# Graph network kernel: value tile 2 of the next graph made inside the aggregation

## The chip, the cores and the metric

The kernel runs on one core of a Trainium2 chip. The metric is the device time of one execution in microseconds; less is better. A core has four computing engines, each with its own instruction stream that is carried out in the order written: TensorE (PE) for matrix products and transposes, VectorE (DVE), ScalarE (ACT) and GpSimd (POOL). SyncE (SP) only starts transfers. Engines wait for each other through semaphores that are written by hand in this kernel.

## The reference

The input `x` holds 16 graphs of 512 nodes with 384 features, and `adj` holds for each graph a 512 x 512 matrix of edges. Two layers are computed, each with a residual:

```
h = max(layernorm(x), 0)
q, k, v = h@Wq+bq, h@Wk+bk, h@Wv+bv          # 6 heads of 64
x = x + softmax(q k^T/8 masked by adj) v @ Wf + bf

h = max(layernorm(x), 0)
f = h @ W                                    # 12 heads of 32
e[n,m] = leaky(src(tanh f)[n] + dst(tanh f)[m]), masked by adj
o = elu(softmax(e) f + b)
g = sigmoid(h @ H_w.T + H_b)
x = x + g*o + (1-g)*h
```

All of it is in float32.

## The kernel before, in words

The graphs are worked through one after the other (loop in lines 1462 to 1464), and 512 nodes are four tiles of 128. One turn of the loop is `layer2(b)`, the second layer of graph b, and then `attention(b + 1)`, the first layer of the next graph. Each of the engines has its own functions of these two names, with its own hand-written order. The work of the two layers is woven together: while `layer2(b)` runs, the queries, the values and the first scores of graph b + 1 are made (the argument `more` says that there is a next graph).

A product of float32 quality is made from three products of split operands (`three`, line 1206): a tile of values (`values`, line 1245) is nine matmuls of 128 x 384 into one bank of PSUM, and ACT copies it to `v_tok` (`value`, line 619). Six banks, `work0`, `work1` and `score0` to `score3`, are shared by many users. `HOME` (line 44) gives each user its bank, and the lists `LAYER2` (line 86) and `attention_order` give the order in which the users of one bank follow each other; from them `place` works out the semaphore counts that a fill and a drain wait for. Value tile 2, query 2, two gate tiles and final tile 1 live in `work1`.

The aggregation of `layer2` has 12 steps n (`STEPS`): three groups of four heads, each over four tiles of neighbours. In a step DVE makes the masked edge weights of three heads (`edges`, line 913). ACT makes the fourth head's maxima in two passes (`last_maxima`, line 658), and POOL multiplies them with the adjacency (`last_edge`, line 506). PE then sums the four heads' messages and denominators (`aggregate`, line 1331). The edge weights have three sets of buffers, so DVE's and POOL's step n waits until PE's step n - 3 is done. After a group of four steps ACT copies its sums (`sums_copy`, line 684); ACT does that for group 1 behind its maxima of step 9.

Behind step 10 PE makes the scores of the next graph's first pair of heads for tile 0 (`scores`, line 1248), then step 11, scores of tile 1, the transposes of final tile 0 (`turn_sums`, line 1358), scores of tile 2, value tile 2, scores of tile 3, value tile 3, the transposes of final tiles 1 to 3, and the scores of the second pair's tile 0. For each tile of scores DVE takes two row maxima with the mask (`maxima`, line 864), ACT two exponentials with row sums (`exps`, line 623), DVE the reciprocal of the row sums (`inverse`, line 880), and POOL multiplies the probabilities with it (`normalise`, line 465). The attention starts with the transposes of these probabilities (`turn_probs`, line 1270). In this stretch DVE also makes the reciprocal of the denominators (`inverse_den`, line 957) and divides the sums (`divide`, line 962).

ACT's order in the same stretch is: exponentials of tile 0, sums copy of group 2, exponentials of tile 1, copy of value tile 2, exponentials of tiles 2 and 3, copy of value tile 3.

Of the kernel before, what the change touches and what calls it, by code (L numbers as in the profile page):

```python
# [68 lines left out]
def both(name, p, t):  # L69
    return [(name, p, t, 0), (name, p, t, 1)]  # L70


def attention_order():
    order = []
    for p in range(NSTEP):
        for c in range(TT):
            order += both("turn", p, c)
            for tile in S_AFTER.get((p, c), ()):
# [7 lines left out]
LAYER2 = ([("out", t) for t in range(TT)]  # L86
          + [("norm2", 0), ("q", 0), ("norm2", 1), ("norm2", 2), ("norm2", 3), ("q", 1),
             ("feat", 0), ("feat", 1), ("feat", 2), ("feat", 3),
             ("gate", 0), ("gate", 1), ("v", 0), ("top", 0), ("gate", 2), ("gate", 3), ("v", 1), ("q", 2), ("num", 1)]
          + both("s", 0, 0) + both("s", 0, 1) + [("fin", 0)] + both("s", 0, 2) + [("v", 2)] + both("s", 0, 3)  # L90
          + [("v", 3), ("fin", 1), ("fin", 2), ("fin", 3)] + both("s", 1, 0))
START_UP = ([("norm1", t) for t in range(TT)]
            + [("k", 0), ("q", 0), ("k", 1), ("q", 1), ("k", 2), ("q", 2), ("v", 0), ("v", 1), ("v", 2), ("v", 3)]
# [32 lines left out]
def build(nc, x, adj, wq, wk, wv, wf, w1, hw, bc, bf, hb, b1, wsd, ident, pick_in, out):  # L126
    with ExitStack() as ctx:  # L127
# [56 lines left out]
        def view(start_kb, *shape):  # L184
            n = int(np.prod(shape))
            v = arena[:, int(start_kb * KB):int(start_kb * KB) + n]
            if len(shape) == 1:
                return v
            names_ = "abc"[:len(shape)]
            return v.rearrange("p (%s) -> p %s" % (" ".join(names_), " ".join(names_)),  # L190
                               **{c: s for c, s in zip(names_, shape)})
# [11 lines left out]
        gate = view(8, TT, D)  # L203
# [105 lines left out]
        def edge_at(n, j):  # L309

            return spare[j] if n % 3 == 2 else edge[:, n % 3 * HG + j]
# [4 lines left out]
        def bank_of(g, *name):  # L316
            return shared[HOME[name]]
# [4 lines left out]
        def mark_drained(ins, g, *name):  # L322
            ins.then_inc(drained_sem[HOME[name]], 1)

        def filled(eng, g, *name):
            bank, before = place(g, *name)
            eng.wait_ge(filled_sem[bank], before + 1)
# [265 lines left out]
        def _(act):  # L593
# [25 lines left out]
            def value(g, t):  # L619
                filled(act, g, "v", t)  # L620
                mark_drained(nc.scalar.activation(v_tok[:, t], bank_of(g, "v", t)[:, 0:D], ACT.Copy), g, "v", t)
# [111 lines left out]
            def layer2(b, more):  # L733
                norm2(b, 0)
                norm2(b, 1)
                norm2(b, 2)
                norm2(b, 3)
                turned_high(b, 1, 0)
                turned_high(b, 1, 1)
                turned_high(b, 1, 2)  # L740
                turned_high(b, 1, 3)
                if more:
                    qk_hi_copy(b + 1, 0, "q")
                    qk_hi_copy(b + 1, 1, "q")

                for t in range(TT):
                    filled(act, b, "feat", t)
                    dst = th[:, t] if t < TT - 1 else acc[0][:, 0:D]
                    nc.scalar.activation(dst, bank_of(b, "feat", t)[:, 0:D], ACT.Tanh).then_inc(th_ready, 1)  # L749

                if more:
                    value(b + 1, 0)
                act.wait_ge(logits_used, b + 1)
                nc.scalar.activation(r_rows[0:NH1], x_rows, ACT.Exp, scale=1.0 - LEAKY)
                nc.scalar.activation(r_full, x_rows, ACT.Exp, scale=1.0 - LEAKY).then_inc(rows_ready, 1)
                drained(act, b, "top", 0)
                nc.scalar.activation(uqT[:, :, 0:NH1], dd, ACT.Exp)
                nc.scalar.activation(uqT[:, :, NH1:NDOT], dd, ACT.Exp, scale=LEAKY - 1.0).then_inc(uq_ready, 1)  # L758
                act.wait_ge(uq_ready, b + 1)
                nc.scalar.activation(nqT[:], uqT[:, :, NH1:NDOT], ACT.Copy, scale=-1.0).then_inc(nq_ready, 1)  # L760
                tanh_gate(b, 0)

                for n in range(STEPS):
                    last_maxima(b, n)
                    if TT - 1 <= n < 2 * TT - 1:
                        bank_adj(b, n - TT + 1)
                    if more and n == 1:
                        value(b + 1, 1)
                    if n in TANH_AT:
                        tanh_gate(b, TANH_AT[n])  # L770
                    if more and n == 4:
                        qk_hi_copy(b + 1, 2, "q")
                    if n % TT == 1 and n > 1:
                        sums_copy(b, n // TT - 1)
                if more:
                    exps(b + 1, 0, 0)
                sums_copy(b, NG - 1)
                if more:
                    exps(b + 1, 0, 1)
                    value(b + 1, 2)  # L780
                    exps(b + 1, 0, 2)
                    exps(b + 1, 0, 3)
                    value(b + 1, 3)
                    pT_copy(b + 1, 0, 0)
                    exps(b + 1, 1, 0)
# [417 lines left out]
        def _(pe):  # L1203
# [41 lines left out]
            def values(g, t):  # L1245
                by_node(g, "v", hT_hi[0], hT_lo[0], "wv", t)
# [84 lines left out]
            def aggregate(b, n):  # L1331
                g, c = n // TT, n % TT
                pe.wait_ge(edge_ready, START + b * STEPS * (HG - 1) + (n + 1) * (HG - 1))
                pe.wait_ge(last_edge_ready, START + b * STEPS + n + 1)
                if g == 0:
                    pe.wait_ge(hu_ready, b * TT + c + 1)
                if n == 0:
                    pe.wait_ge(ctx_ready, (b + 1) * NPAIR)

                num = bank_of(b, "num", 1) if g == 1 else acc[0]  # L1340
                if c == 0 and g == 1:
                    bank_free(pe, b, "num", 1)
                if c == 0 and g == 2:
                    pe.wait_ge(num_drained, START + b * 2 + 1)
                for j in range(HG):
                    f = (g * HG + j) * DH1
                    ins = nc.tensor.matmul(num[j * DH1:(j + 1) * DH1], h_tok[:, c, f:f + DH1],  # L1347
                                           edge_at(n, j), start=(c == 0), stop=(c == TT - 1),
                                           skip_group_check=True)
                if g == 1 and c == TT - 1:  # L1350
                    mark_full(ins, b, "num", 1)
                for j in range(HG):
                    ins = nc.tensor.matmul(acc[1][j * DH1:j * DH1 + NG], u_den[:, c, g, j],  # L1353
                                           edge_at(n, j), start=(n == 0),
                                           stop=(n == STEPS - 1), skip_group_check=True)
                ins.then_inc(agg_done, 1)
# [39 lines left out]
            def layer2(b, more):  # L1396
                pe.wait_ge(ctx_ready, (b + 1) * NPAIR)
                for t in range(TT):
                    by_node(b, "out", ctx_hi, ctx_lo, "wf", t)
                turn_norm(b, 1, 0)  # L1400
                if more:
                    query_key(b + 1, 0, "q")
                turn_norm(b, 1, 1)
                turn_norm(b, 1, 2)
                turn_norm(b, 1, 3)
                if more:
                    query_key(b + 1, 1, "q")

                hT_ready(b, 1)
                for t in range(TT):  # L1410
                    by_node(b, "feat", hT_hi[1], hT_lo[1], "w1", t)
                gate_product(b, 0)
                gate_product(b, 1)
                if more:
                    values(b + 1, 0)
                turn_dots(b)
                gate_product(b, 2)
                spread_top(b)
                gate_product(b, 3)
                pe.wait_ge(rlo_ready, b + 1)  # L1420
                for j in SPREADS:
                    spread(b, j)
                if more:
                    values(b + 1, 1)

                for n in range(STEPS):
                    if more and n == STEPS - 1:
                        scores(b + 1, 0, 0)
                    aggregate(b, n)
                    if more and n == 1:  # L1430
                        query_key(b + 1, 2, "q")
                if more:
                    scores(b + 1, 0, 1)
                turn_sums(b, 0)
                if more:
                    scores(b + 1, 0, 2)
                    values(b + 1, 2)
                    scores(b + 1, 0, 3)
                    values(b + 1, 3)
                turn_sums(b, 1)  # L1440
                turn_sums(b, 2)
                turn_sums(b, 3)
                if more:
                    scores(b + 1, 1, 0)
# [63 lines left out]
```

## Time and profile before

| | |
|---|---|
| median of 3 runs | 1693.16 us (1692.92 to 1693.3) |
| profiled execution | 1694.49 us |
| its span in the profile | 1692.7 us |
| mean granted clock of TensorE | 0.989 |
| share of 16 DMA engines' span, main queue | 16.2% |
| matmuls | 12064 |

The span is the time from the first to the last instruction that the profiler recorded, and the profiled execution's own time is a little longer. The granted clock is a share of full speed. Busy time counts only computing instructions; matmuls overlap, and their ends are modelled, so PE's real pace is read from the distance between starts. A line of the timeline merges like instructions in a row: its start, its length, the engine, the line of the code, the operation with what it writes and reads, the number of instructions, and in brackets the idle time of the engine just before it with what ended it.

### The profile page before, as it was taken

To read this page: it belongs to the slowest core of one execution; us is meant where nothing else is said; L and a number is where in the kernel's file an instruction comes from. 1 tells how busy PE (TensorE), PEld (TensorE's weight loads), DVE (VectorE), ACT (ScalarE), POOL (GpSimd) and SP (SyncE) were. 2 spreads that over 40 slices of the span, in tenths; PEclk is the share of its full clock that TensorE was granted. 3 is DMA by queue.
4 is the path that set the end of the run, shared out by engine and by line. 5 is a ranking of instruction groups with operands and counts; after the bars stand their busy time and mean duration, and the time that the engine had idled before them with its cause. 6 is when DMAs were issued, how large, how long until landed. Compare 5 with 4: busy or idle time off the path is not lost. (4 is left out here: it accounts for less than half of the span.)

```text
span 1692.7 us, 34107 instructions
## 1 busy us (share of the span) xinstructions
PE 1582.0 (93%) x12064; PEld 985.6 (58%) x12064; DVE 1420.8 (84%) x3258; ACT 1036.0 (61%) x2135; POOL 1161.7 (69%) x1398
## 2 busy tenths in 40 slices
PE   6799999999999999999999999999999999999975
PEld 4474746747465574655747466584655747466461
DVE  4778898888989879898888989889898888988867
ACT  2647566574766747567574766747567574766634
POOL 3547677676767768677677766768677677766756
PEclk9899999999999999999999999999999999999998
DMA  6010210302122030210302112030210302102011
GB/s 186 20 70 2 76 51 21 106 2 76 51 51 76 1 105 21 76 51 16 112 1 76 51 48 79 2 97 30 76 51 11 116 2 76 51 26 82 1 49 52
DMA packets 77815, 90.76 MB, mean 54 GB/s; under 512 B 37840, under 2 KB 73296, under 8 KB 73552
## 3 DMA queue, kind: packets, MB, share of 16 engines
q1 hardware_dynamic: 77648, 88.59, 16.2%
q8 instruction: 98, 1.61, 0.4%
q14 instruction: 69, 0.57, 0.1%
HBM read 67.33 MB, written 12.85 MB: 47 GB/s over the span
## 5 line engine op out<-in xcount | busy, mean ns | idle before, releaser
L470 POOL TENSOR_SCALAR arena<-arena,rinv 128x512 f32<-128x512 f32 x384 | 283.0, 753 | 173.7 <-DVE rinv L882 173.7
L635 ACT ACTIVATE arena<-sm,nmax 128x512 f32<-128x512 f32 x384 | 273.3, 714 | 95.8 <-DVE nmax L876 95.7
L876 DVE CUSTOM_DVE_ANT_0 sm<-score,mask 128x512 f32<-128x512 f32 x384 | 247.6, 686 | 49.8 <-PE score L1265 47.9
L513 POOL TENSOR_TENSOR arena<-arena,adjT 128x512 f32<-128x512 f32 x192 | 223.7, 1169 | 84.4 <-ACT arena L672 79.6
L1353 PE MATMUL acc<-arena,u_den 128*3 128x512 f32 x1536 | 201.7, 594 | 0.0
L1298 PE MATMUL acc<-arena,v_tok 128*64 128x512 f32 x768 | 194.7, 611 | 0.8 <-ACT arena L641 0.8
L1281 PEld LDWEIGHTS work<-ident_f,arena 64*128 64x128 f32 x2560 | 100.3, 140 | 107.2 <-DVE arena L886 55.5
L1347 PE MATMUL acc<-arena 128*32 128x512 f32 x1024 | 136.9, 606 | 21.6 <-DVE arena L929 20.0
L477 POOL TENSOR_TENSOR rstd<-var,mhalf 128x1 f32<-128x1 f32 x128 | 68.9, 551 | 119.9 <-DVE var L838 119.9
L672 ACT ACTIVATE arena<-arena,uqT 128x512 f32<-128x512 f32 x192 | 138.8, 723 | 6.3
L886 DVE COPY arena<-work 128x512 f32<-128x512 f32 x160 | 109.5, 684 | 35.2 <-PE work L1281 33.9
L641 ACT ACTIVATE arena<-work 128x512 f32<-128x512 f32 x160 | 94.7, 592 | 70.1 <-PE work L1281 68.4
L1281 PE MATMUL work<-ident_f,arena 64*128 64x64 f32 x2560 | 119.6, 229 | 12.7 <-POOL arena L470 11.1
L929 DVE SCALAR_TENSOR_TENSOR arena<-arena,uqT,score 128x512 f32<-128x512 f32 x192 | 128.8, 734 | 0.3 <-PE acc L1353 0.3
L929 DVE SCALAR_TENSOR_TENSOR arena<-score,uqT,adjT 128x512 f32<-128x512 f32 x192 | 127.6, 734 | 0.0
L929 DVE SCALAR_TENSOR_TENSOR arena<-sm,uqT,score 128x512 f32<-128x512 f32 x192 | 127.6, 733 | 0.0
L1353 PEld LDWEIGHTS acc<-arena,u_den 128*3 128x3 f32 x1536 | 42.6, 86 | 118.4 <-issue 118.4
L503 POOL TENSOR_TENSOR arena<-arena,uqT 128x384 f32<-128x384 f32 x64 | 56.3, 890 | 79.5 <-ACT uqT L758 79.5
L603 ACT ACTIVATE hn<-xres,shift,rstd 128x384 f32<-128x384 f32 x64 | 45.3, 709 | 103.6 <-DVE shift L843 103.6
L1265 PE MATMUL score<-qk_hi 64*128 64x512 f32 x384 | 95.8, 488 | 10.4 <-DVE nmax L876 7.1
L495 POOL TENSOR_TENSOR arena<-arena,wsd_f 128x768 f32<-128x768 f32 x48 | 88.2, 1866 | 22.2 <-ACT arena L749 22.2
L1347 PEld LDWEIGHTS acc<-arena 128*32 128x32 f32 x1024 | 22.9, 108 | 105.8 <-DVE arena L929 93.9
(186 smaller groups left out, 4299.2 us busy)
## 6 DMA issues: line engine op xcount, KB each, us to landing
arena<-r_scratch SPq DMA_DIRECT2D x16, 1024.0 KB, 4.6
sm<-r_scratch SPq DMA_DIRECT2D x16, 1024.0 KB, 6.7
x_in<-in_x SPq DMA_DIRECT2D x16, 768.0 KB, 4.5
xb<-in_x SPq DMA_DIRECT2D x16, 768.0 KB, 4.6
out_x<-xres SPq DMA_DIRECT2D x64, 192.0 KB, 1.9
adj_u<-in_adj SPq DMA_DIRECT2D x16, 256.0 KB, 2.9
adjT<-adj_b SPq DMA_TRANSPOSE x64, 2.5
arena<-in_wk SPq DMA_DIRECT2D x1, 576.0 KB, 6.6
```

Source lines behind the costliest of these rows:

```text
L470: nc.gpsimd.tensor_scalar(pr, pr, rinv[:, p, t, i:i + 1], 1.0, ALU.mult, ALU.mult).then_inc(probs_ready, 1)
L513: nc.gpsimd.tensor_tensor(edge_at(n, HG - 1), t_ring[:, n % 2], adjT[:, n % TT], ALU.mult).then_inc(last_edge_ready, 1)
L635: nc.scalar.activation(probs[p % 2 * 2 + i][:, t], sm[:, n % NSM], ACT.Exp, scale=-1.0, bias=nmax[:, p, t, i:i + 1], accum_out=rsum[:, p, ...
L672: nc.scalar.activation(t_ring[:, n % 2], t_ring[:, n % 2], ACT.Identity, bias=uqT[:, c, NH1 + h:NH1 + h + 1]).then_inc(max_ready, 1)
L876: mark_drained(nc.vector.tensor_tensor_reduce(sm[:, n % NSM], bank_of(g, "s", p, t, i)[:], mask[:, t], 1.0, 3.0e38, ALU.add, ALU.min, nmax ...
L886: mark_drained(nc.vector.tensor_copy(pT_half[p, c][:, :, 0], bank_of(b, "turn", p, c, 0).rearrange("p (a n) -> p a n", n=DH0)), b, "turn", ...
L929: nc.vector.scalar_tensor_tensor(out=edge_at(n, j), in0=spread_at(g, j), scalar=uqT[:, c, q:q + 1], in1=adjT[:, c] if g == 0 else adj_bank(c),
L1265: ins = nc.tensor.matmul(bank_of(g, "s", p, t, i)[:], l[rows, 0, p, q], r[rows, 1, p], start=(n == 0), stop=(n == len(terms) - 1))
L1281: ins = nc.tensor.transpose(bank_of(b, "turn", p, c, half)[:, at:at + DH0], probs[p % 2 * 2 + i][rows, t, c * P:(c + 1) * P], ident_f[rows ...
L1298: ins = nc.tensor.matmul(acc[p % 2][i * DH0:(i + 1) * DH0], v_tok[:, c, f:f + DH0], pT[p, c][:, i], start=(c == 0), stop=(c == TT - 1))
L1347: ins = nc.tensor.matmul(num[j * DH1:(j + 1) * DH1], h_tok[:, c, f:f + DH1], edge_at(n, j), start=(c == 0), stop=(c == TT - 1), skip_group ...
L1353: ins = nc.tensor.matmul(acc[1][j * DH1:j * DH1 + NG], u_den[:, c, g, j], edge_at(n, j), start=(n == 0), stop=(n == STEPS - 1), skip_group ...
```

## The change

Value tile 2 of the next graph is made by PE directly behind aggregation step 7, and no longer between the scores of tiles 2 and 3. ACT copies it behind its maxima of step 9 and ahead of the sums copy of group 1, and no longer between the exponentials of tiles 1 and 2. The list of bank users is changed to match.

```diff
@@ LAYER2 @@
-             ("gate", 0), ("gate", 1), ("v", 0), ("top", 0), ("gate", 2), ("gate", 3), ("v", 1), ("q", 2), ("num", 1)]
-          + both("s", 0, 0) + both("s", 0, 1) + [("fin", 0)] + both("s", 0, 2) + [("v", 2)] + both("s", 0, 3)
+             ("gate", 0), ("gate", 1), ("v", 0), ("top", 0), ("gate", 2), ("gate", 3), ("v", 1), ("q", 2), ("num", 1), ("v", 2)]
+          + both("s", 0, 0) + both("s", 0, 1) + [("fin", 0)] + both("s", 0, 2) + both("s", 0, 3)
@@ ACT, layer2 @@
                     if more and n == 1:
                         value(b + 1, 1)
+                    if more and n == 9:
+                        value(b + 1, 2)
...
                 if more:
                     exps(b + 1, 0, 1)
-                    value(b + 1, 2)
                     exps(b + 1, 0, 2)
@@ PE, layer2 @@
                     aggregate(b, n)
+                    if more and n == 7:
+                        values(b + 1, 2)
...
                     scores(b + 1, 0, 2)
-                    values(b + 1, 2)
                     scores(b + 1, 0, 3)
```

## Rows read from the trace of the kernel before

**Rows 1.** The page: busy us of each engine, share of the span, instructions.

```profile
PE 1582.0 (93%) x12064; PEld 985.6 (58%) x12064; DVE 1420.8 (84%) x3258; ACT 1036.0 (61%) x2135; POOL 1161.7 (69%) x1398
```

**Rows 2.** Stretches: length, busy us of each engine, granted clock, DMA share, GB/s.

```profile
core 0: us, PE busy (x) PEld busy (x) DVE busy (x) ACT busy (x) POOL busy (x), PEclk, DMA share, GB/s
...
956.00:960.00 4.00, 4.00 (x36) 0.82 (x32) 4.00 (x8) 3.26 (x5) 3.87 (x6) 1.00 0.00 0
```

**Rows 3.** Timeline of PE, aggregation steps 7 to 11 and the scores behind.

```profile
954.44 1.06 PE L1347 MATMUL work<-arena 128*32 128x512 f32 x8 [0.32 <-POOL arena L513]
...
956.35 1.06 PE L1347 MATMUL acc<-arena 128*32 128x512 f32 x8
...
958.13 1.06 PE L1347 MATMUL acc<-arena 128*32 128x512 f32 x8
...
960.11 1.06 PE L1347 MATMUL acc<-arena 128*32 128x512 f32 x8
...
961.96 0.49 PE L1265 MATMUL score<-qk_hi 64*128 64x512 f32 x2
...
962.86 1.06 PE L1347 MATMUL acc<-arena 128*32 128x512 f32 x8
...
964.71 0.50 PE L1265 MATMUL score<-qk_hi 64*128 64x512 f32 x2
...
965.88 0.55 PE L1366 MATMUL work<-ident_f,arena 128*128 128x128 f32 x3 [0.21 <-ACT arena L689]
...
967.36 0.44 PE L1209 MATMUL work<-wv_hi,hT_hi 128*128 128x384 f32 x1
...
969.12 0.51 PE L1265 MATMUL score<-qk_hi 64*128 64x512 f32 x2
...
970.03 0.45 PE L1209 MATMUL work<-wv_hi,hT_hi 128*128 128x384 f32 x1
...
971.70 0.49 PE L1366 MATMUL work<-ident_f,arena 128*128 128x128 f32 x3
```

**Rows 4.** Timeline of DVE: edges of steps 8 to 11, then maxima and reciprocals.

```profile
954.05 7.97 DVE L929 SCALAR_TENSOR_TENSOR arena<-sm,uqT,score 128x512 f32<-128x512 f32 x12
...
965.88 0.69 DVE L876 CUSTOM_DVE_ANT_0 sm<-score,mask 128x512 f32<-128x512 f32 x1 [0.35 <-PE score L1265]
...
967.91 0.68 DVE L876 CUSTOM_DVE_ANT_0 sm<-score,mask 128x512 f32<-128x512 f32 x1
...
969.13 0.16 DVE L882 RECIPROCAL rinv<-rsum 128x2 f32<-128x2 f32 x1
970.31 0.69 DVE L876 CUSTOM_DVE_ANT_0 sm<-score,mask 128x512 f32<-128x512 f32 x1 [1.02 <-PE score L1265]
...
972.33 0.23 DVE L959 RECIPROCAL rden<-work 128x12 f32<-128x12 f32 x1 [0.64 <-PE work L1367]
...
973.07 0.16 DVE L882 RECIPROCAL rinv<-rsum 128x2 f32<-128x2 f32 x1
...
974.60 0.68 DVE L876 CUSTOM_DVE_ANT_0 sm<-score,mask 128x512 f32<-128x512 f32 x1
```

**Rows 5.** Timeline of ACT: sums copy, value copy, exponentials of tiles 2 and 3.

```profile
956.42 0.60 ACT L687 ACTIVATE arena<-work 128x512 f32<-128x512 f32 x1 [0.61 <-PE acc L1353]
...
969.23 0.49 ACT L621 ACTIVATE v_tok<-work 128x384 f32<-128x384 f32 x1 [1.09 <-PE work L1209]
969.62 0.72 ACT L635 ACTIVATE arena<-sm,nmax 128x512 f32<-128x512 f32 x1
...
971.04 0.72 ACT L635 ACTIVATE arena<-sm,nmax 128x512 f32<-128x512 f32 x1
...
972.38 0.19 ACT L635 ACTIVATION_READ_ACCUMULATOR arena<-sm,nmax 128x1 f32 x1
```

**Rows 6.** Timeline of POOL: product of step 10, and two normalisations behind it.

```profile
958.47 1.17 POOL L513 TENSOR_TENSOR arena<-arena,adjT 128x512 f32<-128x512 f32 x1
...
967.48 1.38 POOL L470 TENSOR_SCALAR arena<-arena,rinv 128x512 f32<-128x512 f32 x2
...
973.43 1.38 POOL L470 TENSOR_SCALAR arena<-arena,rinv 128x512 f32<-128x512 f32 x2 [0.17 <-DVE rinv L882]
```

## The prediction

> **What bounds the kernel now.** I read the page first: the busy line [rows 1] has TensorE (PE) at 93%, VectorE (DVE) at 84%, POOL at 69%, ScalarE (ACT) at 61%. The span holds one pattern sixteen times, so a share of the whole says little. Next came the stretches: in 956 to 960 us of one graph, late in its aggregation, DVE is busy 4.00 of 4.00 us and PE shows 4.00 too, at a granted clock of 1.00, its 2.4 GHz level [rows 2]. The clock is therefore no term. Matmuls overlap in the trace, so PE's real gaps are read from the distances between its starts. That is the third view, the timeline of PE, DVE, ACT and POOL over 954 to 975 us [rows 3 to 6]. Three other graphs show the same waits in the same places, so one graph stands for all.
>
> The reader is to see two regimes there. Up to 962.02 us DVE makes the edges back to back: 12 in 7.97 us, 1.99 us for a step of three [rows 4]. Steps 9 and 10 of PE start at 958.13 and 960.11, 0.07 us behind the third edge of their step [rows 3, 4]; 0.07 us is my hand-over between engines from here on. After 962 us PE sets the pace, and DVE waits for it twice: 1.02 us before the fourth maxima at 970.31, and 0.64 us before the reciprocal at 972.33 [rows 4]. The end of the whole, a loop of graphs, moves by what one graph moves, times the 15 graphs that have a successor (14 in the loop, one call behind it).
>
> **The change, part by part.** Its work is unchanged: nine matmuls and one ACT copy per graph, no DMA, nothing on SP's queue, no instruction on POOL or DVE. The bank order is unchanged as well: in work1 value tile 2 still stands behind query 2 and ahead of final tile 1, and query 2's bank is drained after edge step 5, so the bank costs nothing. Only the places differ, on PE and on ACT.
>
> *PE.* The nine matmuls take 1.76 us from their first start to the next product (967.36 to 969.12), 1.67 us where transposes follow (970.03 to 971.70) [rows 3]. Ahead of an aggregation step no such row exists. Between these ends I take 1.76, the row with large matmuls behind it. Step 7 starts at 954.44 and a step ahead of other products lasts 1.85 us (960.11 to 961.96) [rows 3]. So value tile 2 starts at 956.29, and step 8 at 958.05 instead of 956.35. Step 9 follows by 1.78 us (956.35 to 958.13) at 959.83, and PE is free for step 10 at 961.61 instead of 960.11: 1.50 of the 1.76 us are not covered by PE's gaps.
>
> *ACT.* The copy now stands ahead of the sums copy of group 1 and of the last maxima of steps 10 and 11. It can start 1.87 us after the first matmul (967.36 to 969.23) [rows 3, 5], at 958.16, and holds ACT for 0.39 us (969.23 to 969.62) [rows 5]. The sums copy goes from 956.42 to 958.55, 2.13 us later, and the maxima of step 10 behind it by as much. POOL's product of step 10 then moves from 958.47 to 960.60 and ends 1.17 us on, at 961.77 [rows 6]. With the hand-over PE's step 10 starts at 961.84, not at 961.61. So ACT's wait adds 0.23 us to PE's 1.50: 1.73 us.
>
> That ACT doesn't pass a waiting copy is in the rows: the first maximum of tile 2 ends at 968.59 (967.91 plus 0.68), yet its exponential starts at 969.62, behind the copy that had waited 1.09 us [rows 4, 5]. The Trainium skill, page "PSUM — Partial Sum Buffer", section "Engine vs sequencer instructions", says of ScalarE, VectorE and GpSimdE that their queues are strict FIFO. By that rule the 0.23 us is paid, and the trace agrees; without it the no-change case below would hold.
>
> *What is late next.* From step 10 PE runs as before: scores 0 1.85 us on, step 11 after 0.90, scores 1 after 1.85 (960.11, 961.96, 962.86, 964.71) [rows 3]; now 963.69, 964.59, 966.44. The transposes of final tile 0 came 3.92 us behind scores 0 (965.88), now 967.61. Scores 2 behind them keep their 1.48 us (to 967.36), then scores 3 start at 969.09, since tile 2 is gone; value tile 3 0.91 us later at 970.00, final tile 1 1.67 us later at 971.67 [rows 3]. It was 971.70. PE has regained all that it had lost, and nothing more: its gaps in the aggregation were filled, but the wait for POOL came instead, and the wait ahead of final tile 0 stays.
>
> DVE and ACT do not regain theirs. The maxima of scores 1 start 1.17 us after it (964.71 to 965.88), those of tile 2 2.03 us later (967.91) [rows 3, 4]; now 967.61 and 969.64. Exponentials start 0.73 us behind their maximum (970.31 to 971.04), and the four of tiles 2 and 3 take 2.95 us with the last accumulator (969.62 to 972.57) [rows 4, 5]. So: 969.64, 970.37, 973.32. Each pair of maxima with its reciprocal is 1.30 us (967.91, reciprocal at 969.13 with 0.08 us until the next), so tile 3's end by 972.24, in time for final tile 1 at 972.30; the reciprocal of row sums 3 is due 0.74 us later (972.33 to 973.07) [rows 4], at 973.04. Its operand is there only at 973.32 plus 0.07, 973.39. Before, the operand came at 972.57 and waited 0.50 us for DVE; now DVE waits. The reciprocal is 0.32 us later than its 973.07, and with it all behind it on DVE: final tiles 2 and 3 and the maxima of the next pair at 974.60 [rows 4], on which the attention's scores depend through their banks.
>
> POOL's last normalisation waits for the same reciprocal (973.43, idle 0.17) [rows 6] and moves by the same 0.32, to 973.75. Its own queue is late too: 2.13 us at 967.48, so the fourth pair can start at 969.61 plus three pairs of 1.38, 973.75. The two agree; POOL adds nothing, but has no margin left.
>
> Two covers are thin. Scores 3 need the banks of the maxima of tile 1, done at 967.61 plus 1.22, 968.83, 0.26 us ahead of 969.09. Were that cover gone, each 0.1 us would delay final tile 1 and could be hidden under the 0.32. Edges of step 11 need step 8 done: 958.05 plus about 1.98 (the sums copy started that long after step 7, 954.44 to 956.42) [rows 3, 5], 960.03, when DVE has just reached them; a few hundredths at most, before a DVE gap.
>
> Sum: 15 times 0.32 is 4.8 us on the profiled execution's 1694.49 (span 1692.7): 1699.3. The median shown is 1693.16, 1.33 us below that execution; the same 4.8 gives 1698.0.
>
> **The rivals.** *Faster:* PE alone sets the end, and DVE's 1.02 and 0.64 us of waiting for it are the evidence. Then the gain is what PE's gaps hold: 0.06 ahead of step 8 (1.91 against 1.85), 0.20 ahead of step 10 (1.98 against 1.78), 0.21 ahead of final tile 0 [rows 3]: 0.47 times 15, 7.0 us, 1686.1. It decides if the exponentials of tile 3 end before about 972.6. Against it: four exponentials in 2.95 us behind scores that start 1.5 us late at best. The Trainium skill, page "Perfetto Trace Analysis", section "Optimization Strategy", says that regimes with different most-contended engines may gain from being interleaved, and this change does that. By that rule this case would hold; the trace bears out the two regimes, but not the slack on ACT.
>
> *No change:* ACT's wait costs POOL and PE nothing, or the order holds less strictly than I read. Step 10 starts at 961.61, scores 1 at 966.21, the operand is ready at 973.16, 0.09 us behind 973.07: 1.3 us in all, 1694.5. A PE pitch shorter by 0.1 us, or an accumulator passed on sooner, brings it to zero; so would a gap of 0.3 us later in the attention that swallows the delay. I saw none in the chain of dependent scores, but each small wait there is a chance.
>
> *Slower still:* POOL without margin. If its normalisations are 0.2 us later than 973.75, the transposes of the next graph wait for them, 0.52 times 15 is 7.8 us: 1701.0.
>
> **How the numbers follow.** A measurement of this kernel can tell about 0.2%, 3.4 us, or 0.23 us per graph, from no change. The forecast, 0.32 per graph, is near that limit: 0.39, and 0.11 for the worse case. No change has 0.33, faster 0.17. That makes slower 0.50, same 0.33, faster 0.17. The forecast's own range is 1695.5 to 1700.5. The range for 8 in 10 reaches over the no-change case to most of the faster one, and to the worse one plus a microsecond: 1687 to 1702.
>
> **What would show it.** Right, step by step: in the aggregation ACT idle about 2 us ahead of the value copy, named PE; the group 1 sums copy and POOL's step 10 about 2.1 us later; a gap of about 0.2 us on PE ahead of step 10, named POOL. DVE's idle time ahead of its first maxima longer by some 1.7 us, its 1.02 us ahead of tile 3's maxima gone, and a new wait of about 0.3 us ahead of the reciprocal of row sums 3, named ACT's exponential. Wrong: step 10 starting before 961.6 in these terms, final tile 1 clearly earlier than now, that reciprocal not waiting, or the 0.3 us gone again before the next graph's aggregation.

## The result, and the profile after

The changed kernel takes 1698.14 us (median of 9 runs, 1696.36 to 1698.92), the kernel before beside it 1693.3 us (9 runs, 1692.08 to 1695.89). The ratio is 1.0025, 95% interval 1.0015 to 1.0035: slower by 4.84 us, just over what can be told from no change. The profiled execution of after took 1697.39 us, its span is 1695.6 us.

What one graph costs is read from the copy of the denominators on DVE (L1133 before, L1134 after), which every graph has once. From the copy of the first graph to that of the fifteenth the trace of before shows 1425.84 us, that of after 1430.39 us: 4.55 us more. The median of these 14 distances between copies went from 101.66 to 102.03 us. This median is called the period below; +0.37 us is the change's cost in one graph.

The page of after, the busy line and one of the costly groups, and behind them the same group in the page of before:

```profile
PE 1578.7 (93%) x12064; PEld 986.5 (58%) x12064; DVE 1421.6 (84%) x3258; ACT 1033.0 (61%) x2135; POOL 1158.7 (68%) x1398
...
L513 POOL TENSOR_TENSOR arena<-arena,adjT 128x512 f32<-128x512 f32 x192 | 223.4, 1167 | 116.5 <-ACT arena L672 113.7
```

```profile
L513 POOL TENSOR_TENSOR arena<-arena,adjT 128x512 f32<-128x512 f32 x192 | 223.7, 1169 | 84.4 <-ACT arena L672 79.6
```

No engine's busy time in [rows 1] moved by more than 3.3 us. The group shows more: POOL's idle time ahead of its products went from 84.4 to 116.5 us, nearly all of it put down to ACT.

In the graph shown, step 7 of the aggregation starts at 955.67 us, 1.23 us later than in before (954.44) [rows 3]. So 1.23 us is taken off a time of after when it is set against before. The numbers of the lines named are higher by one in after, from L780 on. The timeline of PE in after:

```profile
955.67 1.06 PE L1348 MATMUL work<-arena 128*32 128x512 f32 x8 [0.31 <-POOL arena L513]
...
957.53 0.44 PE L1210 MATMUL work<-wv_hi,hT_hi 128*128 128x384 f32 x1
...
959.29 1.06 PE L1348 MATMUL acc<-arena 128*32 128x512 f32 x8
...
961.03 1.04 PE L1348 MATMUL acc<-arena 128*32 128x512 f32 x8
...
963.13 1.07 PE L1348 MATMUL acc<-arena 128*32 128x512 f32 x8 [0.21 <-POOL arena L513]
...
967.73 0.50 PE L1266 MATMUL score<-qk_hi 64*128 64x512 f32 x2
...
968.91 0.55 PE L1367 MATMUL work<-ident_f,arena 128*128 128x128 f32 x3 [0.22 <-ACT arena L689]
...
972.94 0.49 PE L1367 MATMUL work<-ident_f,arena 128*128 128x128 f32 x3
...
975.93 0.46 PE L1282 MATMUL work<-ident_f,arena 64*128 64x64 f32 x8 [0.44 <-POOL arena L470]
976.60 0.27 PE L1282 MATMUL work<-ident_f,arena 64*128 64x64 f32 x2 [0.20 <-POOL arena L470]
```

The value tile (957.53) stands between steps 7 and 8. Ahead of step 10 there is a wait of 0.21 us for POOL that [rows 3] lacks, and the two waits in the last two lines, in the attention of the next graph, are together 0.64 us, where before has a single one of 0.21 us. That one, and the first maxima of DVE in before:

```profile
974.86 0.27 PE L1281 MATMUL work<-ident_f,arena 64*128 64x64 f32 x2 [0.21 <-POOL arena L470]
...
963.09 0.69 DVE L876 CUSTOM_DVE_ANT_0 sm<-score,mask 128x512 f32<-128x512 f32 x1 [1.07 <-PE score L1265]
```

ACT, POOL and DVE of the same graph in after:

```profile
959.39 0.49 ACT L621 ACTIVATE v_tok<-work 128x384 f32<-128x384 f32 x1 [2.36 <-PE work L1210]
959.78 0.59 ACT L687 ACTIVATE arena<-work 128x512 f32<-128x512 f32 x1
...
961.82 1.17 POOL L513 TENSOR_TENSOR arena<-arena,adjT 128x512 f32<-128x512 f32 x1 [2.25 <-ACT arena L672]
...
970.82 1.37 POOL L470 TENSOR_SCALAR arena<-arena,rinv 128x512 f32<-128x512 f32 x2
972.51 4.03 POOL L470 TENSOR_SCALAR arena<-arena,rinv 128x512 f32<-128x512 f32 x6 [0.32 <-DVE rinv L883]
...
966.12 0.69 DVE L877 CUSTOM_DVE_ANT_0 sm<-score,mask 128x512 f32<-128x512 f32 x1 [2.77 <-PE score L1266]
...
972.23 0.67 DVE L877 CUSTOM_DVE_ANT_0 sm<-score,mask 128x512 f32<-128x512 f32 x1
...
973.58 0.23 DVE L960 RECIPROCAL rden<-work 128x12 f32<-128x12 f32 x1
973.84 0.56 DVE L965 TENSOR_TENSOR arena<-work,rden 128x384 f32<-128x384 f32 x1
974.63 0.17 DVE L883 RECIPROCAL rinv<-rsum 128x2 f32<-128x2 f32 x1 [0.23 <-ACT arena L635]
...
976.16 0.68 DVE L877 CUSTOM_DVE_ANT_0 sm<-score,mask 128x512 f32<-128x512 f32 x1
...
977.38 0.69 DVE L887 COPY arena<-work 128x512 f32<-128x512 f32 x1
977.98 0.68 DVE L877 CUSTOM_DVE_ANT_0 sm<-score,mask 128x512 f32<-128x512 f32 x1
```

The reader is to see a hand-over down the engines. ACT stands 2.36 us ahead of the value copy, POOL 2.25 us ahead of its product of step 10, PE 0.21 us ahead of step 10. DVE's wait ahead of the first maxima is 2.77 us (1.07 before); in return its 1.02 us ahead of the maxima of tile 3 [rows 4] is gone (972.23 here). Then comes the new wait, 0.23 us by the label, for ACT's last exponential. The maxima of the next pair start at 976.16; less 1.23 that is 974.93, and it was 974.60 [rows 4]: 0.33 us late. Behind the reciprocal DVE runs without a gap, past these maxima to the copy at 977.38 and the next maxima at 977.98.

### The profile page after: what moved, and what is told of

It is laid out like the page before. It is cut to its first block and busy times, and to the rows that moved or that the text cites. A ratio compares the mean times of both kernels' runs of the same rounds, so it can differ in the third digit from the quotient of the medians.

```text
span 1695.6 us, 34107 instructions
## 1 busy us (share of the span) xinstructions
PE 1578.7 (93%) x12064; PEld 986.5 (58%) x12064; DVE 1421.6 (84%) x3258; ACT 1033.0 (61%) x2135; POOL 1158.7 (68%) x1398
## 5 line engine op out<-in xcount | busy, mean ns | idle before, releaser
L513 POOL TENSOR_TENSOR arena<-arena,adjT 128x512 f32<-128x512 f32 x192 | 223.4, 1167 | 116.5 <-ACT arena L672 113.7
L1299 PEld LDWEIGHTS acc<-arena,v_tok 128*64 128x64 f32 x768 | 42.3, 135 | 72.0 <-issue 50.0
```

What stands on the lines that cost most here:

```text
L513: nc.gpsimd.tensor_tensor(edge_at(n, HG - 1), t_ring[:, n % 2], adjT[:, n % TT], ALU.mult).then_inc(last_edge_ready, 1)
L1299: ins = nc.tensor.matmul(acc[p % 2][i * DH0:(i + 1) * DH0], v_tok[:, c, f:f + DH0], pT[p, c][:, i], start=(c == 0), stop=(c == TT - 1))
```

## The experiments

All times are medians, ratios are against the kernel before, run beside it on the same chip. In each, what is told of the period is to be set against 101.66 us.

**Is it ACT's wait? copy_late.** After, with ACT's copy behind everything that ACT still has to do for the aggregation. PE's order is that of after.

```diff
-                    if more and n == 9:
-                        value(b + 1, 2)
...
                 sums_copy(b, NG - 1)
                 if more:
+                    value(b + 1, 2)
                     exps(b + 1, 0, 0)
```

> TensorE as in the changed kernel (value tile 2 behind step 7), but ScalarE copies it only behind its last maxima, ahead of the exponentials of tile 0, where it has some 3.7 us of idle time. Theory (ScalarE's in-order wait for value tile 2 holds up the maxima of step 10, so POOL's product and TensorE's step 10 come about 0.3 us late, and these 0.3 us are what the reciprocal of row sums 3 is late): the gap before step 10 goes, scores 1 are 1.45 us later than in the kernel before instead of 1.79, and the time is that of the kernel before within 1 us (1693 to 1694.5, ratio 0.9995 to 1.0008). Rival (the 1.76 us by which TensorE delays the scores is the cause, whatever ScalarE does): about +4 us, 1697.3.

Measured: 1690.23 us, 0.9986 (0.9977 to 0.9995), period 101.58. The theory's side, but 2.8 us below its range. Its timeline, PE, ACT, POOL and DVE:

```profile
953.32 1.06 PE L1347 MATMUL work<-arena 128*32 128x512 f32 x8 [0.31 <-POOL arena L513]
...
958.70 1.04 PE L1347 MATMUL acc<-arena 128*32 128x512 f32 x8
...
960.41 1.04 PE L1347 MATMUL acc<-arena 128*32 128x512 f32 x8
...
964.99 0.50 PE L1265 MATMUL score<-qk_hi 64*128 64x512 f32 x2
...
958.54 0.47 ACT L621 ACTIVATE v_tok<-work 128x384 f32<-128x384 f32 x1
...
969.77 4.04 POOL L470 TENSOR_SCALAR arena<-arena,rinv 128x512 f32<-128x512 f32 x6 [0.64 <-DVE rinv L882]
...
971.88 0.17 DVE L882 RECIPROCAL rinv<-rsum 128x2 f32<-128x2 f32 x1 [0.24 <-ACT arena L635]
```

Step 10 comes 7.09 us behind step 7 (960.41 less 953.32), in after 7.46 (963.13 less 955.67): ACT's wait costs 0.37 us there. And two steps without a gap are 1.71 us apart (958.70 to 960.41), not 1.78. DVE still waits for the exponential. POOL has idle time to spare here (0.64 us against 0.32 ahead of the second pair), yet its last three pairs start 4.78 us behind scores 1 (964.99 to 969.77), as in after (967.73 to 972.51), at the reciprocal of row sums 1. That POOL's queue ran late in after therefore cost nothing in this stretch.

**A copy still later. copy_old_place.** After, with the copy between the exponentials of tiles 1 and 2, where before has it.

```diff
                     exps(b + 1, 0, 1)
+                    value(b + 1, 2)
                     exps(b + 1, 0, 2)
```

> TensorE as in the changed kernel, ScalarE's copy of value tile 2 back at its old place between the exponentials of tiles 1 and 2. Theory: same as the late copy, 1693 to 1694.5, since ScalarE idles about 0.5 us there in the changed kernel and the copy takes 0.39. Rival (TensorE's delay of the scores alone): about 1697.3. If the copy in the chain of exponentials matters after all, up to 0.39 us per graph, 1699.

Measured: 1691.8 us, 0.9992 (0.9983 to 1.0001), period 101.59. The same as copy_late, within the interval: once the copy is out of the aggregation, its exact place is worth little.

**The same wait made longer. copy_behind_8.** After, with the copy one step earlier on ACT.

```diff
-                    if more and n == 9:
+                    if more and n == 8:
                         value(b + 1, 2)
```

> The changed kernel with ScalarE's copy one step earlier, behind the maxima of step 8, so that its wait for TensorE is longer by the 1.4 us of one step's maxima and holds up the maxima of step 9 too. Theory: POOL's products of steps 9 and 10 come late, TensorE's step 10 starts about 1.35 us later than in the changed kernel, and all of it is passed on: 15 x 1.35 = 20 us, 1718. Rival (ScalarE's wait is covered, TensorE's 1.76 us are the cause): no change against the changed kernel, 1698.

Measured: 1719.11 us, 1.0151 (1.0137 to 1.0165), period 103.39. As expected. PE, ACT and POOL:

```profile
971.69 0.49 ACT L621 ACTIVATE v_tok<-work 128x384 f32<-128x384 f32 x1 [3.77 <-PE work L1210]
...
973.63 1.16 POOL L513 TENSOR_TENSOR arena<-arena,adjT 128x512 f32<-128x512 f32 x1 [3.40 <-ACT arena L672]
...
974.93 1.06 PE L1348 MATMUL acc<-arena 128*32 128x512 f32 x8 [1.42 <-POOL arena L513]
```

One step of difference in where a copy waits is worth 21 us. ACT's wait is 1.41 us longer (3.77 against 2.36), as it has one step's maxima less behind it when it comes to the copy. So the product of step 9 now comes late as well, PE waits 1.42 us for it, and scores 1 come 1.36 us later than in after, counted from the first edge of step 8 (13.82 against 12.46 us, medians of 15 graphs).

**Is it the reciprocal that waits for the exponential? recip_swapped and both_swaps.** recip_swapped lets DVE take the reciprocal of a final tile ahead of the one that waits:

```diff
+                inverse_den(b, 2)
                 inverse(b + 1, 0, 3)
-                inverse_den(b, 2)
```

> The changed kernel with one swap on VectorE: the reciprocal of the denominators of final tile 2 goes ahead of the reciprocal of row sums 3, which waited 0.23 us for its exponentials. Theory (this wait is what delays the maxima of the next pair): the wait is covered, the maxima come 0.23 us earlier, 15 x 0.23 = 3.5 us less than the changed kernel, 1694.7. Rival (POOL's queue, late by 2.1 us, sets the start of the next attention): no gain, 1698.

Measured: 1696.37 us, 1.0019 (1.001 to 1.0028), period 101.91. Of 0.37 us, 0.12 came back. In the graph of that trace which answers to the one above, the first maxima start at 965.93, 0.19 us ahead of after's, and those of the next pair at 975.71, 0.45 ahead, so 0.26 was gained there; but PE's transposes still wait for POOL (0.46 and 0.20 us), whose normalisations run on without a gap, 4.04 us for three pairs. And DVE now waits for PE behind that, one copy later:

```profile
976.92 0.69 DVE L887 COPY arena<-work 128x512 f32<-128x512 f32 x1
...
977.67 0.69 DVE L877 CUSTOM_DVE_ANT_0 sm<-score,mask 128x512 f32<-128x512 f32 x1
```

The second line starts 0.75 us behind the first, in after 0.60 (977.38 to 977.98), as PE's scores of that tile have gained nothing: they start at 976.52, which with the 0.19 us is where after has them (976.70). 0.26 less these 0.15 is the tenth of a microsecond that the period gained, so the chain through POOL ends about that much ahead of the reciprocal's. both_swaps tries to free POOL too, with the reciprocal of row sums 1 between the two maxima of tile 2:

```diff
-                    maxima(b + 1, 0, 2)
-                    inverse(b + 1, 0, 1)
+                    maxima(b + 1, 0, 2, lambda: inverse(b + 1, 0, 1))
```

> The changed kernel with the swap of recip_swapped, and besides it the reciprocal of row sums 1 put between the two maxima of tile 2, so that POOL's second normalisation starts some 0.3 us earlier. The swap alone gave 0.12 us per graph of the 0.23 that it should; its trace shows the second pair's scores waiting for POOL's last normalisation instead. Theory (wait of the reciprocal and POOL's late queue are two chains that both end at the start of the attention, a few tenths apart): with both eased the period falls by 0.2 to 0.3 us against the changed kernel, 1693.5 to 1695. Rival (POOL plays no part, the swap was just worth less): as recip_swapped, 1696.4 or more.

Measured: 1696.48 us, 1.002 (1.0011 to 1.0029), period 101.86. A miss: no gain over recip_swapped. POOL's wait moved to the reciprocal of row sums 2 (0.23 us), and its last pair starts only 0.05 us earlier behind scores 1, the 0.05 of the period. Three chains end within some tenths of each other, DVE's reciprocals, POOL's normalisations and ACT's exponentials; taking one away shows the next.

**What is the value tile worth at all? value_left_out.** Before, without the nine matmuls and the copy of value tile 2 for all graphs but the first (that part of the computation is left out, and the tile's entry in the list of bank users with it).

```diff
-                    value(b + 1, 2)
...
-                    values(b + 1, 2)
```

> The kernel before without value tile 2 of the graphs behind the first (matmuls and copy are left out, the attention uses the old tile). Theory: before_step_0 already hides the whole value tile, and the exponentials of tiles 2 and 3 set the end of the stretch, so leaving it out gains no more than before_step_0, 1675 to 1677. Rival (TensorE's 1.76 us count wherever they stand): 15 x 1.76 below the kernel before, 1667, or less.

Measured: 1671.02 us, 0.9873 (0.986 to 0.9887), period 100.23. A miss: 1.43 us a graph, more than expected, and most of the 1.76 us that the matmuls take. The stretch from scores 1 to the maxima of the next pair was 9.89 us (964.71 to 974.60 [rows 3, 4]) and is 8.43 here (951.24 to 959.67). It is 8.43 in after as well (967.73 to 976.16) and in copy_late (964.99 to 973.42): wherever the tile goes, moving it out of there is worth 1.46 us, and the exponentials set the end (each shows 0.23 or 0.24 us of waiting for them).

So a place in the aggregation can be priced by one number: the time from the first edge of step 8 to scores 1. It is 10.66 us in before (954.05 to 964.71). In after it is 12.45 (955.28 to 967.73), 1.79 more; less 1.46 that gives +0.33. In copy_late it is 12.06 (952.93 to 964.99), 1.40 more, giving -0.06. The measured periods say +0.37 and -0.08.

**Earlier places. behind_step_5 and before_step_0.** behind_step_5 is after with the nine matmuls two steps earlier on PE and the copy one step earlier on ACT.

```diff
-                    if more and n == 9:
+                    if more and n == 8:
                         value(b + 1, 2)
...
-                    if more and n == 7:
+                    if more and n == 5:
                         values(b + 1, 2)
```

> The changed kernel with TensorE's nine matmuls behind step 5 instead of step 7, and ScalarE's copy behind the maxima of step 8, when they are done. Theory: TensorE's gaps ahead of steps 6, 7, 8 and 10 take in about 1 us of the 1.76, scores 1 come about 0.75 us later than in the kernel before instead of 1.45, and the reciprocal of row sums 3 is 0.65 to 0.75 us earlier than before: 15 times that, 1682 to 1684. Rival (any place in the aggregation is worth the same as copy_late): 1690.

Measured: 1683.37 us, 0.9947 (0.9931 to 0.9962), period 101.05, as expected. First edge of step 8 to scores 1 is 11.50 us (947.29 to 958.79): 0.84 more than in before, less 1.46 is -0.62; measured -0.61.

before_step_0 is after with the tile made behind value tile 1, ahead of the first step, and copied behind ACT's maxima of step 2. Both old places go, and in the list of bank users the tile stands ahead of query 2.

```diff
+                    if more and n == 2:
+                        value(b + 1, 2)
...
                     values(b + 1, 1)
+                    values(b + 1, 2)
```

> Value tile 2 made ahead of step 0 of the aggregation, behind value tile 1, where TensorE idles 1.15 us, and copied behind ScalarE's maxima of step 2; query 2 follows it in the bank. Theory: TensorE's idle time before step 0 and at steps 6 and 7 takes in the 1.76 us, step 10 is at most 0.1 us later than in the kernel before, and the scores stretch is 1.76 us shorter on TensorE; the reciprocal of row sums 3 then waits for the exponentials and is 1.2 to 1.3 us earlier than before: 15 times that, 1674 to 1676. Rival (the value tile between the scores is hidden anyway, since exponentials and maxima set that stretch): 1690 to 1694. Rival (TensorE's time alone counts): 1667.

Measured: 1676.46 us, 0.9901 (0.9888 to 0.9915), period 100.60, as expected, and faster than both kernels of the change. The time from edge to scores 1 is that of before again, 10.66 us. But the edges from step 0 to step 8 take 17.61 us (926.62 to 944.23), in before 17.21 (936.84 to 954.05): 0.40 of 1.46 is lost there.

**Where the 0.40 went.** In before_step_0 (first two lines) and in before (last two), DVE's four small shifts for the graph after next, which stand behind the edges of step 3, and the POOL product beside them:

```profile
934.35 1.17 POOL L513 TENSOR_TENSOR arena<-arena,adjT 128x512 f32<-128x512 f32 x1 [1.14 <-ACT arena L672]
...
934.52 1.22 DVE L844 SCALAR_TENSOR_TENSOR shift<-mv,rstd 128x1 f32<-128x1 f32 x4
```

```profile
944.18 1.17 POOL L513 TENSOR_TENSOR arena<-arena,adjT 128x512 f32<-128x512 f32 x1 [0.83 <-ACT arena L672]
...
944.74 0.83 DVE L843 SCALAR_TENSOR_TENSOR shift<-mv,rstd 128x1 f32<-128x1 f32 x4
```

Four instructions on 128x1 take 1.22 and 0.83 us, and both groups end 0.2 us behind POOL's product (935.52, 945.35). Taken one by one, only the first is long, 1.01 and 0.62 us. It starts while the product runs and ends with it. Two kernels moved the shifts behind the last step, before_shifts_late from before and step_0_shifts_late from before_step_0:

```diff
-                    if more2 and n == 3:
+                    if more2 and n == STEPS - 1:
                         for t in range(TT):
                             shifts(b + 2, 0, t)
```

> The kernel before with the same move of the shifts. Theory: VectorE's edges end 0.8 us earlier, but POOL's products of steps 6 to 8 stay, so TensorE's step 10 comes only 0.3 us earlier, 15 x 0.3 = 4.5 us, 1688 to 1689. Rival (edges have slack here, the value tile between the scores hides it): 1692 to 1693.

> before_step_0 with VectorE's four small layer norm shifts of the graph after next moved from behind edge step 3 to behind edge step 11, ahead of VectorE's idle time. In before_step_0 scores 1 came 0.40 us later than in value_left_out; its trace has the shifts at 1.22 us instead of 0.83, and in both kernels they end 0.14 us after POOL's product of step 4. Theory (a short VectorE operation is held while POOL's product runs, and that lengthens the edges): 1.15 us go from VectorE's edges, TensorE then follows POOL and its own pace, step 10 comes about 0.6 us earlier, 15 x 0.6 = 9 us less than before_step_0, 1666 to 1669. Rival (ScalarE's extra copy alone makes the 0.40 us, the edges have slack): 1675 to 1677.

Measured: 1705.67 us, 1.0071 (1.0054 to 1.0088), and 1694.06 us, 1.0013 (1.0002 to 1.0025). Both missed badly: 12.5 us lost on before, 17.6 on before_step_0, where a gain was expected. The second kernel's trace, DVE and POOL, then PE and stretches of 1 to 2 us with the granted clock in the last column but two:

```profile
1063.60 1.02 DVE L844 SCALAR_TENSOR_TENSOR shift<-mv,rstd 128x1 f32<-128x1 f32 x1
...
1063.58 1.02 POOL L536 TENSOR_TENSOR xb<-xb,bias_f 128x384 f32<-128x384 f32 x1
...
1064.54 1.04 DVE L844 SCALAR_TENSOR_TENSOR shift<-mv,rstd 128x1 f32<-128x1 f32 x1
...
1064.56 1.01 POOL L536 TENSOR_TENSOR xb<-xb,bias_f 128x384 f32<-128x384 f32 x1
...
1065.50 1.04 DVE L844 SCALAR_TENSOR_TENSOR shift<-mv,rstd 128x1 f32<-128x1 f32 x1
...
1069.24 0.55 PE L1367 MATMUL work<-ident_f,arena 128*128 128x128 f32 x3 [1.97 <-ACT arena L689]
```

```profile
1069.00:1070.00 1.00, 0.76 (x6) 0.59 (x8) 0.73 (x4) 1.00 (x4) 0.53 (x2) 1.00 0.00 0
1070.00:1071.00 1.00, 1.00 (x6) 0.81 (x8) 0.72 (x2) 0.60 (x2) 1.00 (x2) 0.51 0.00 0
1071.00:1072.00 1.00, 1.00 (x8) 0.70 (x6) 0.46 (x1) 0.00 (x0) 0.23 (x1) 0.50 0.00 0
1072.00:1074.00 2.00, 2.00 (x10) 1.46 (x7) 2.00 (x8) 1.72 (x5) 0.87 (x2) 0.64 0.00 0
```

At the new place POOL runs four bias additions on end, and three shifts (in some graphs two) each last as long as one addition. The first maxima, which stand behind the shifts on DVE, come late, and ACT and PE with them. PE stands idle for 1.97 us, and here the granted clock then falls to 0.50, its 1.2 GHz level, and is back at 1.00 some 3 us later. It does not do so each time. Eleven graphs of this trace have a wait of 1.96 to 1.98 us there, and the clock fell with six of them; what tells the two kinds apart is not shown. Another graph, without a fall:

```profile
459.51 0.55 PE L1367 MATMUL work<-ident_f,arena 128*128 128x128 f32 x3 [1.97 <-ACT arena L689]
```

```profile
459.50:461.00 1.50, 1.49 (x12) 1.19 (x14) 1.19 (x5) 1.37 (x4) 1.03 (x3) 1.00 0.00 0
```

The theory had it that a shift is held by a POOL instruction beside it, and the shifts show that here too. It had not looked at what POOL does at the new place.

**The shifts where POOL is idle. step_0_shifts_between and before_shifts_between.** The shifts go between the first two edges of step 3, in POOL's 1.14 and 0.83 us of waiting for ACT (in the fences above).

```diff
                 for j in range(HG - 1):
+                    if j == 1 and between:
+                        between()
```

> The kernel before_step_0 with one more move: VectorE's four shifts of the graph after next stand between the first and second edge of step 3 instead of behind that step, so that they fall into the 1.14 us in which POOL waits for ScalarE (933.21 to 934.35) and not beside its product (934.35 to 935.52). Theory (a small VectorE instruction that runs beside a POOL product waits for that product's end): the four take some 0.35 us (four starts of about 0.08 us) instead of 1.22, the edges of step 8 start 0.85 us earlier, and 14 graphs gain 12 us: 1664.5 us (1662 to 1668). Rival 1: the 0.40 us lost against the kernel before is all that comes back, the rest being taken by TensorE: 14 times 0.40, 1671 us. Rival 2: the shifts wait for something that POOL's product only coincides with; they take 1.2 us at the new place too and the time stays at 1676.

> The kernel before with the same move alone: the four shifts between the first and second edge of step 3, where POOL waits 0.83 us for ScalarE (943.35 to 944.18). Theory: they take 0.35 us instead of 0.83; the edges behind start 0.45 to 0.5 us earlier, and 14 graphs gain 6.5 us: 1686.5 us (1685 to 1689). Rival 1: what is gained in the edges is lost at the next hand-over to TensorE: 1690 to 1693. Rival 2: the place of the shifts beside POOL's product is no cause: 1693.

Measured: 1667.22 us, 0.9848 (0.9834 to 0.9861), period 99.97; and 1688.25 us, 0.9971 (0.9959 to 0.9982), period 101.38. The theory's side for both and inside its ranges, with some three quarters of the gain that it named (9.2 of 12 us, 5.1 of 6.5). The first, DVE and POOL:

```profile
928.85 0.35 DVE L844 SCALAR_TENSOR_TENSOR shift<-mv,rstd 128x1 f32<-128x1 f32 x4
...
930.44 4.26 DVE L932 SCALAR_TENSOR_TENSOR arena<-arena,uqT,score 128x512 f32<-128x512 f32 x6
...
926.47 2.38 POOL L513 TENSOR_TENSOR arena<-arena,adjT 128x512 f32<-128x512 f32 x2
929.99 1.17 POOL L513 TENSOR_TENSOR arena<-arena,adjT 128x512 f32<-128x512 f32 x1 [1.13 <-ACT arena L672]
```

The four shifts take 0.35 us, as expected, 0.87 less than in before_step_0. The edges from step 0 to step 8 take 16.97 us for 17.61: 0.64 less, the 0.63 of the period. In before_shifts_between they take 16.88 (median of its graphs), so of the 0.40 us that before_step_0 had lost there, 0.09 are left. The missing 0.23 us is in the edges of steps 4 and 5, which take 4.26 us (4.03 in before_step_0): the first edge of step 5 starts at 932.63, and the code lets it wait for step 2 of PE, whose last matmul ends at 932.49. This kernel is 26 us faster than the kernel before, with the same instructions.

## Why the prediction came out as it did

The time was forecast at 1698.0 us, 4.8 us over before, and came out at 1698.14, 4.84 over. The path to it, in the prediction's terms (1.23 us taken off):

**PE's nine matmuls, 1.76 us.** 956.30 for 956.29; step 8 at 958.06 for 958.05; step 9 at 959.80 for 959.83. Right.

**ACT's copy and the in-order queue.** Copy at 958.16 and sums copy at 958.55, both as reckoned; POOL's product at 960.59 for 960.60, step 10 at 961.90 for 961.84, with a POOL wait of 0.21 us where about 0.2 was named. The place and the order came as forecast. But the price that was put on ACT's wait, 0.23 us, is the step that failed. copy_late shows 0.37 at step 10 and 0.45 in the period (102.03 against 101.58). The pitch of PE was taken as 1.78 us from a row in which PE waited for DVE's edges; where PE is the late one it is 1.74 in after (959.29 to 961.03) and 1.71 in copy_late, so PE alone would have been ready for step 10 at 961.54 (959.80 plus 1.74), not at 961.61. The forecast did not feel it, because step 10 hung on POOL. The no-change rival did: it was priced at +1.3 us, and copy_late, which is that case, measured 2.8 us below before. Its condition, not its sign, was weighed: ACT's wait did cost.

**The new wait, 0.32 us.** The label says 0.23, but a label counts from the end of the instruction ahead (973.84 plus 0.56), while in [rows 4] the reciprocal started 0.74 us behind the start of the one at 972.33. By starts: due at 973.58 plus 0.74, 974.32; started at 974.63, 0.31 late. The maxima of the next pair are 0.33 late, the period 0.37. Final tile 1 came as reckoned (971.71 for 971.67). That the reciprocal came within 0.01 us of its forecast (973.40 for 973.39) was luck in part: the exponentials ended 0.05 us later than reckoned (973.37 for 973.32), and the hand-over to DVE took 0.03 us, not 0.07. recip_swapped shows what this wait is worth by itself: with it eased, 0.12 of 0.37 came back, and the next chain set the end.

**POOL "adds nothing".** This step missed. Its last pair was to start at 973.75; by three pairs in 4.03 us from 972.51 on it started at about 975.20, which is 973.97, 0.22 later, because POOL first waited 0.32 us for the reciprocal of row sums 1. The sum had run three pairs on end from the first and left that wait out. It was not POOL's late queue that did this, as copy_late shows. It is the case of the rival "slower still", and PE's transposes did wait for POOL, 0.44 and 0.20 us. Yet its price did not follow: scores 1 of the next pair are late by 0.50 us (976.70 less 1.23 against 974.97), the ones behind them by 0.33 (977.61 less 1.23 against 976.05), as before had a gap ahead of these that took the rest. Of the two, reciprocal and POOL, it is the reciprocal that sets the 0.33 in after: behind it DVE has no gap, while PE stands 0.35 us for DVE's maxima ahead of the scores at 979.43. recip_swapped, where DVE is 0.26 us earlier and the period gains 0.12, shows POOL close behind.

**The faster rival** was to hold if the exponentials of tile 3 ended before about 972.6; they ended at 974.60, 973.37. It was rightly put low. Elsewhere in this kernel the same nine matmuls do gain among the aggregation's steps: 16.6 us ahead of step 0, 9.4 behind step 5, and 2.8 even behind step 7 once ACT's copy is out of the way, where after lost 4.8. The Trainium skill, page "Perfetto Trace Analysis", section "Optimization Strategy", says that interleaving regimes with different most-contended engines may improve performance. These places agree with it. The prediction had looked at PE's gaps in the four last steps, not at how far before the maxima PE can catch up.

## What to carry to other kernels

Price a moved instruction by what stands behind it on every queue that it enters, not only on the busiest engine: here the copy in ACT's queue decided between -3, +5 and +26 us while PE's order stayed the same. Of the three places on PE that were tried here, the earlier was the better each time, since the stretch has more gaps left in which to give the delay back before its end is read. And look at small instructions on DVE whose time is several times that of their like: the cause may be what POOL does beside them, and a place nearby may cost almost nothing: here one 1.3 us earlier took 0.35 us instead of 1.22.

## What the runs showed of the hardware

A DVE instruction of 0.15 us (the median of the shifts is 0.146) that reads two operands from SBUF lasted up to 1.14 us (in before_step_0) when a POOL instruction ran beside it, and ended with that. The edges, on 128x512, ran beside the same POOL products at 0.66 us from start to start; by the code one of their two tensors lies in a bank of PSUM. The Trainium skill, page "SBUF — State Buffer", section "Who interferes with whom", says that a DVE instruction with two SBUF inputs contends with a GpSimd instruction that reads SBUF, and that one with at most one such input, outside its 2-port modes, does not. These traces agree: 0.35 us for four beside an idle POOL, 0.83 and 1.22 beside part of a product, 2.0 or 3.0 beside additions on end. No run changed where the operands of one and the same instruction lie, so that it is the second SBUF operand is argued, not shown.

After 1.97 us without a matmul PE's granted clock stood at 0.51 and 0.50 in the next stretches of step_0_shifts_late shown above, while before_step_0 shows 1.00 in all of its stretches from 142 to 1600 us. A row of two score matmuls took 0.63 us at the lower level and 0.40 at the higher. What one such fall costs can be read from graphs of that trace that are alike but for it. With the wait of 1.97 us in a graph and shifts of 3.0 us in the next, the distance of two copies is 102.73 us with a fall (from 355.22) and 101.49 without (from 663.65); with shifts of 2.0 us in the next it is 101.78 (from 1067.69) and 100.50 (from 765.15). That is 1.24 and 1.28 us. Six falls make an estimate of some 7.5 us of the 17.6 that step_0_shifts_late lost.
